# Keys turned by quadrants from head to head, a mask of 16 small tiles, half of a low part on GpSimd, and an earlier turn of h's second tile

## The diff under test

1. Scores: `k_sb` holds each group's keys twice in a row (256 columns), and head j of a group takes them beginning at column 128 - 32 j, so that the keys of head j come out turned round by j quadrants of the output partitions. The mask, which was four bf16 products of 128 x 128 by 128 x 512 per group in two pairs, becomes 16 bf16 products of 32 x 32 by 32 x 512 per group, all after the second half of the exponentials. ScalarE's copies of the keys write 256 columns instead of 128, and one new copy of 128 x 1024 makes `ctx_twice`.
2. Values: to have the values turned in the same way, they are computed as 4 x 4 products 128 columns wide (before: 4 x 2 products 256 columns wide), with turned `ctx_twice`; the columns of `wv` are put in another order on the host.
3. The low part of the second half of `wp` is computed by GpSimd ahead of the gather of adapter 3, and no longer by VectorE behind the maxima of group 1.
4. `transpose_h(1)` stands within `adapt_0`, ahead of its last block, and no longer behind it.
5. Four products of the identity with itself into an unused part of a bank stand ahead of `turn(3)`.

```diff
--- before.py
+++ after.py
@@ -16,6 +16,7 @@
 EPS = 1e-5
 WARM_UP, WARM_UP_X = 14, 8
 BLOCK = 32
+FILL = 4
 CENTRED_BY_ACT = (1, 2, 3)
 
 
@@ -75,9 +76,12 @@
 
         adapter = [sb(f"adapter{k}", [P, KB * C], F32)[:] for k in range(NK - 1)]
         adapter.append(adapter[1])
-        k_sb = sb("k_sb", [P, GROUPS, M], F32)
+
+        k_sb = sb("k_sb", [P, GROUPS, 2 * M], F32)
         q_sb = sb("q_sb", [P, 2, TOK], F32)
         v_sb = sb("v_sb", [P, C], F32)
+
+        ctx_twice = sb("ctx_twice", [P, KB, 2 * M], F32)
         probs = [sb(f"probs{i}", [P, HG, TOK], F32) for i in range(2)]
 
         PROBS = (probs[0][:], probs[1][:], second_sb[:].rearrange("p (h n) -> p h n", h=HG), probs3[:])
@@ -163,7 +167,7 @@
         xn_a, xn_v, xt_mm = (sem(n) for n in ("xn_a", "xn_v", "xt_mm"))
         mean_ready, h_ready, ht_mm, ht_hi_ready, ht_lo_ready = (sem(n) for n in ("mean_ready", "h_ready", "ht_mm", "ht_hi_ready", "ht_lo_ready"))
 
-        k_mm, k_ready, v_mm, v_ready = (sem(n) for n in ("k_mm", "k_ready", "v_mm", "v_ready"))
+        k_mm, k_ready, ctx_twice_ready, v_mm, v_ready = (sem(n) for n in ("k_mm", "k_ready", "ctx_twice_ready", "v_mm", "v_ready"))
         q0_mm, q0_ready, q_mm, q_ready = (sem(n) for n in ("q0_mm", "q0_ready", "q_mm", "q_ready"))
         wq0_hi_ready, wq0_lo_ready = sem("wq0_hi_ready"), sem("wq0_lo_ready")
         xt_hi_ready, xt_lo_ready, wq_hi_ready, wq_lo_ready = (
@@ -262,6 +266,9 @@
             pool.wait_ge(tanh_ready, 1)
             nc.gpsimd.tensor_scalar(bias_p[:], bias_p[:], tanh_g[:, 0:1], 0.0, ALU.mult, ALU.add).then_inc(bias_p_ready, 1)
 
+            pool.wait_ge(res_ready, T)
+            pool.wait_ge(wp_hi_ready, 2)
+            nc.gpsimd.tensor_tensor(wp_lo[:, 2:4, :], wp_sb[:, 2:4, :], wp_hi[:, 2:4, :].bitcast(F32), ALU.subtract).then_inc(wp_lo_ready, 1)
             for k in range(3, NK):
                 pool.wait_ge(w_in[k - 3], 16)
                 load_adapter(k)
@@ -357,7 +364,7 @@
 
             def keep_k(g):
                 act.wait_ge(k_mm, g + 1)
-                nc.scalar.copy(k_sb[:, g, :], K_BANK[g]).then_inc(k_ready, 1)
+                nc.scalar.copy(k_sb[:, g, :].rearrange("p (i n) -> p i n", i=2), K_BANK[g].unsqueeze(1).to_broadcast([P, 2, M])).then_inc(k_ready, 1)
 
             act.wait_ge(small_in, 16)
             nc.scalar.activation(tanh_g[:], consts[:, GATE:GATE + 2], ACT.Tanh).then_inc(tanh_ready, 1)
@@ -374,6 +381,8 @@
             high_queries(second_sb[:, 3 * KB * P:4 * KB * P], (1,), second_in)
             keep_q0(1)
             high_queries(third_sb[:], (2, 3), third_in)
+            nc.scalar.copy(ctx_twice[:].rearrange("p k (i n) -> p k i n", i=2),
+                           ctx_t.unsqueeze(2).to_broadcast([P, KB, 2, M])).then_inc(ctx_twice_ready, 1)
 
             def high_projection(i):
                 act.wait_ge(wp_in, 16)
@@ -589,7 +598,6 @@
                 nc.vector.tensor_tensor(x_sb[:, t, :], x_sb[:, t, :], bias_p[:], ALU.add).then_inc(res_ready, 1)
             quarter_maxima(1)
             maxima(1)
-            low_projection(1)
             add_adapter(1, 0)
             add_adapter(1, 1)
             add_adapter(2, 0)
@@ -714,18 +722,24 @@
                         last.then_inc(q_mm, 1)
 
             def values(k, halves):
+
                 if k == 0:
                     pe.wait_ge(wv_in, 16)
                     pe.wait_ge(k_ready, 3)
+                    pe.wait_ge(ctx_twice_ready, 1)
                 for i in halves:
-                    last = mm(b7[:, half(i)], ctx_t[:, k, :], wv_sb[:, k, half(i)], start=(k == 0 and i == 0), stop=(k == KB - 1),
-                              skip_group_check=True)
+                    for j in (2 * i, 2 * i + 1):
+                        last = mm(b7[:, tile(j)], ctx_twice[:, k, M - D * j:2 * M - D * j], wv_sb[:, k, tile(j)],
+                                  start=(k == 0 and j == 0), stop=(k == KB - 1), skip_group_check=True)
                 if k == KB - 1 and 1 in halves:
                     last.then_inc(v_mm, 1)
 
-            def masks(heads):
-                for j in heads:
-                    mm(sc[:, j, :], eye_bf[:], mask_bf[:], start=True, stop=False, skip_group_check=True)
+
+            def add_masks():
+                for j in range(HG):
+                    for q in range(HG):
+                        mm(sc[rows((q + j) % HG), j, :], eye_bf[rows(q), rows(q)], mask_bf[rows(q), :], start=True, stop=False,
+                           skip_group_check=True)
 
             def scores(g):
                 if g == 0:
@@ -735,7 +749,7 @@
                     pe.wait_ge(q_ready, g)
                     pe.wait_ge(k_ready, g + 1)
                 for j in range(HG):
-                    last = mm(sc[:, j, :], k_sb[rows(j), g, :], q_sb[rows(j), g % 2, :], start=False, stop=True,
+                    last = mm(sc[:, j, :], k_sb[rows(j), g, M - D * j:2 * M - D * j], q_sb[rows(j), g % 2, :], start=False, stop=True,
                               skip_group_check=True)
                 last.then_inc(s_mm, 1)
 
@@ -763,7 +777,7 @@
                 if g == 3:
                     pe.wait_ge(exp_ready, 8)
                 for j in range(HG):
-                    at = D * (HG * g + j)
+                    at = P * j + D * g
                     last = mm(O_BANK[g][rows(j), :], v_sb[:, at:at + D], PROBS[g][:, j, :], start=True, stop=True,
                               skip_group_check=True)
                 last.then_inc(num_mm, 1)
@@ -821,9 +835,8 @@
             transpose_x(0)
             pe.wait_ge(mask_ready, 1)
             pe.wait_ge(eye_ready, 1)
-            masks((0, 1))
+            add_masks()
             transpose_x(1)
-            masks((2, 3))
             pe.wait_ge(first_in, 16)
             pe.wait_ge(zero_ready, 1)
             keys(0)
@@ -842,11 +855,9 @@
             subtract_maxima(0)
             keys(2)
             keys(3, (0, 1))
-            pe.wait_ge(exp_ready, 1)
-            masks((0, 1))
             keys(3, (2, 3))
             pe.wait_ge(exp_ready, 2)
-            masks((2, 3))
+            add_masks()
             scores(1)
 
             queries(2, range(11))
@@ -856,11 +867,9 @@
             subtract_maxima(1)
             values(1, (0, 1))
             values(2, (0,))
-            pe.wait_ge(exp_ready, 3)
-            masks((0, 1))
             values(2, (1,))
             pe.wait_ge(exp_ready, 4)
-            masks((2, 3))
+            add_masks()
             scores(2)
 
             values(3, (0, 1))
@@ -870,10 +879,8 @@
             subtract_maxima(2)
             sums(0, ALL)
             numerators(0)
-            pe.wait_ge(exp_ready, 5)
-            masks((0, 1))
             pe.wait_ge(exp_ready, 6)
-            masks((2, 3))
+            add_masks()
             scores(3)
 
             pe.wait_ge(q_ready, GROUPS - 1)
@@ -881,6 +888,8 @@
             pe.wait_ge(mix_cols_ready, 1)
             mm(b4[:], mix_cols[:], b_rows[:], start=True, stop=True).then_inc(bias_mm, 1)
             sums(1, ALL)
+            for _ in range(FILL):
+                mm(b5[:, 3 * P:4 * P], eye, eye, start=True, stop=True)
             turn(3)
             numerators(1)
             subtract_maxima(3)
@@ -938,6 +947,8 @@
                 for k in range(KB):
                     if k % 2 == 0:
                         pe.wait_ge(w_ready, k // 2 + 1)
+                    if k == KB - 1:
+                        transpose_h(1)
                     last = mm(FFN_BANK[0], probs[1][:, 0, k * P:k * P + P], four(adapter[0])[:, k, :], start=(k == 0), stop=(k == KB - 1))
                 last.then_inc(ffn_mm, 1)
 
@@ -946,7 +957,6 @@
             project(3, 2, LOW)
             project(3, 3, HIGH)
             adapt_0()
-            transpose_h(1)
             project(3, 3, LOW)
             for t in range(1, T - 1):
                 adapt(t, t, slice(0, C), (0, 2))
@@ -995,7 +1005,8 @@
     shared = {
         'second': np.concatenate([group(wkv, 1), group(wkv, 2), group(wkv, 3), group(wq, 1)], 1),
         'third': np.concatenate([group(wq, 2), group(wq, 3)], 1),
-        'wv': rows_over_partitions(wkv[:, C:]),
+
+        'wv': rows_over_partitions(wkv[:, C:].reshape(C, -1, HG, D).transpose(0, 2, 1, 3).reshape(C, C)),
         'wproj': rows_over_partitions(inputs['L0_xattn_Wproj']),
         'bproj': np.ascontiguousarray(inputs['L0_xattn_bproj']),
         'ffn_w': np.ascontiguousarray(w.reshape(-1, C, KB, P).transpose(0, 3, 2, 1)).reshape(-1, KB * C),
```

## The program it belongs to

```python
def _L0_xattn_ref(x, context, mask, Wq, Wkv, Wproj, bproj):
    B, N, C = x.shape                      # 2, 2048, 512
    M, H = context.shape[1], NUM_HEADS     # 128, 16
    d = C // H                             # 32
    q = (x @ Wq).reshape(B, N, H, d).transpose(0, 2, 1, 3)
    kv = (context @ Wkv).reshape(B, M, 2, H, d)
    k = kv[:, :, 0].transpose(0, 2, 1, 3)
    v = kv[:, :, 1].transpose(0, 2, 1, 3)
    attn = jnp.einsum('bhnd,bhmd->bhnm', q, k) * d ** (-0.5)
    attn = jnp.where(mask[:, None, :, :], neg, attn)
    attn = softmax1(attn)                  # softmax with one extra column of zeros
    out = jnp.einsum('bhnm,bhmd->bhnd', attn, v)
    return out.transpose(0, 2, 1, 3).reshape(B, N, C) @ Wproj + bproj

def _L0_ffn_ref(x, W, b, ids, weights):    # 8 adapters of 32, each 512 x 512
    out = jnp.einsum('k,kod,bsd->bso', weights, W[ids], x)
    return out + jnp.einsum('k,ko->o', weights, b[ids])

x = x + jnp.tanh(g_xattn[0]) * _L0_xattn_ref(_layernorm(x), ctx_1024, mask, Wq, Wkv, Wproj, bproj)
x = x + jnp.tanh(g_ffn[0]) * _L0_ffn_ref(_layernorm(x), W, b, ids, weights)
```

## Where the time went without the edit

| What | us |
|---|---|
| median of three executions | 83.88 |
| the profiled execution's own time | 84.08 |
| its span (slowest core, core 2) | 82.2 |
| spans of the eight cores | 80.6 to 82.2 |
| TensorE matmul busy, 398 instructions | 74.5 (91%) |
| VectorE busy | 64.2 (78%) |
| ScalarE busy | 39.4 (48%) |
| GpSimd busy | 35.9 (44%) |
| chain that ended last: TensorE, DMA, VectorE, ScalarE | 42%, 21%, 14%, 5% of the span |

### One profiled run, no edit

The page is one execution under the profiler, slowest core; times in us unless marked ns, Lnnn a source line. Parts: engine busy times, 40 slices in busy tenths (PEclk is TensorE's granted clock), DMA queues, the critical chain, the costliest instruction groups (busy, mean ns, idle before and its releaser), DMA issues.

```text
span 82.2 us, 1116 instructions; the slowest of 8 cores (80.6 to 82.2 us)
## 1 busy us (share of the span) xinstructions
PE 74.5 (91%) x398; PEld 48.4 (59%) x400; DVE 64.2 (78%) x106; ACT 39.4 (48%) x55; POOL 35.9 (44%) x41
## 2 busy tenths in 40 slices
PE   2999889979998999999999699999999997999960
PEld 2777559937775586556423111488688444867850
DVE  2008995829799779997999799999879998976640
ACT  4100774760299585509766519950800955062000
POOL 2007850187500136544440696998190000399700
PEclk9999999999999999999999999999999999999999
DMA  0899999999999999979999950069900000000651
GB/s 8 205 237 301 283 291 303 313 333 379 319 319 331 322 344 303 327 291 343 279 299 295 363 203 4 0 126 193 191 0 0 0 0 0 0 8 0 255 191 64
DMA packets 3493, 16.49 MB, mean 201 GB/s; under 512 B 408, under 2 KB 792, under 8 KB 2080
## 3 DMA queue, kind: packets, MB, share of 16 engines
q0 software_dynamic: 1472, 9.45, 38.0%
q1 hardware_dynamic: 1872, 6.82, 25.9%
q10 hardware_dynamic: 144, 0.15, 0.9%
HBM read 14.32 MB, written 1.05 MB: 187 GB/s over the span
## 4 chain that ended last, share of the span: by engine, by line
PE 42%; DMA 21%; DVE 14%; ACT 5%; issue 5%; SPq 5%; POOL 3%; POOLq 1%; DVEq 0%
DMA wp_sb<-in_wproj 21%; PE sc L802 7%; PE b L802 6%; PE b L711 5%; PE sc L941 4%; PE b L721 4%; PE b L929 3%; POOL x_sb L297 3%; DVE adapter L504 3%; DVE quarter_max L466 3%; PE sc L738 3%; ACT probs L354 2%; PE sc L728 2%; DVE shift_row L475 2%; DVE lo L518 1%
## 5 line engine op out<-in xcount | busy, mean ns | idle before, releaser
L229 POOL DMA_INDIRECT adapter<-in_ffn_w,w_index x8 | 10.2, 1270 | 18.2 <-DMA adapter<-in_ffn_w,w_index 13.2
L466 DVE TRANSPOSE_TENSOR_REDUCE quarter_max<-sc 128x64 f32<-128x2048 f32 x4 | 9.2, 2298 | 2.0 <-PE sc L738 2.0
L277 POOL TENSOR_TENSOR adapter<-adapter 128x1024 f32<-128x1024 f32 x3 | 7.1, 2379 | 6.0 <-ACT adapter L340 3.9
L297 POOL TENSOR_TENSOR x_sb<-x_sb,bias_f 128x512 f32<-128x512 f32 x4 | 5.1, 1289 | 9.4 <-DVE lo L518 9.4
L815 PE MATMUL b<-shift_row 128*128 128x512 f32 x22 | 7.8, 532 | 1.4 <-DVE shift_row L547 1.4
L340 ACT ACTIVATE adapter<-adapter,mix 128x2048 f32<-128x2048 f32 x3 | 6.0, 2007 | 5.1 <-DMA adapter<-in_ffn_w,w_index 5.1
L815 PEld LDWEIGHTS b<-shift_row 128*128 128x128 f32 x22 | 5.9, 273 | 3.0 <-DVE shift_row L547 1.4
L354 ACT ACTIVATE probs<-sc 128x1024 f32<-128x1024 f32 x6 | 5.8, 1026 | 3.5 <-PE sc L749 3.5
L504 DVE SCALAR_TENSOR_TENSOR adapter<-adapter,mix 128x1024 f32<-128x1024 f32 x6 | 7.3, 1272 | 0.0
L447 DVE BATCH_NORM_STATS2 bn<-x_sb 128x6 f32<-128x512 f32 x4 | 2.7, 686 | 4.8 <-DMA x_sb<-in_x 4.8
L738 PE MATMUL sc<-q_sb,k_sb 32*128 32x512 f32 x32 | 4.6, 640 | 0.5 <-issue 0.5
(11 more groups left out here) (136 smaller groups left out, 178.4 us busy)
## 6 DMA issues: line engine op xcount, KB each, us to landing
x_sb<-in_x SPq DMA_DIRECT2D x2, 512.0 KB, 6.3
second_sb<-in_second SPq DMA_DIRECT2D x1, 1024.0 KB, 12.9
wp_sb<-in_wproj SPq DMA_DIRECT2D x1, 1024.0 KB, 17.4
wv_sb<-in_wv SPq DMA_DIRECT2D x1, 1024.0 KB, 22.6
adapter<-adapter POOLq DMA_DIRECT2D x2, 512.0 KB, 5.5
first_sb<-in_first SPq DMA_DIRECT2D x1, 768.0 KB, 10.1
out<-x_sb SPq DMA_DIRECT2D x3, 256.0 KB, 2.3
third_sb<-in_third SPq DMA_DIRECT2D x1, 512.0 KB, 13.8
```

Source lines behind the costliest of these rows:

```text
L229: nc.gpsimd.indirect_dma_start(out=adapter[k], out_offset=None, in_=ffn_w, in_offset=bass.IndirectOffsetOnAxis(ap=w_index[:, k:k + 1], axi ...
L277: nc.gpsimd.tensor_tensor(adapter[3][:, columns_of(i)], adapter[3][:, columns_of(i)], adapter[k][:, columns_of(i)], ALU.add).then_inc(pool ...
L297: nc.gpsimd.tensor_tensor(x_sb[:, t, :], x_sb[:, t, :], bias_f[:], ALU.add).then_inc(x1b_ready, 1)
L466: nc.vector.tensor_reduce(quarter_max[:, :, 0:TB], sc[:].rearrange("p h (b i) -> p h b i", i=BLOCK), AX.X, ALU.max, apply_transpose=True). ...
```

## On the chip

The edit cost 0.83% of the run time.

The changed kernel took a median of 85.04 us against 83.93 us for the kernel before, 17 executions of each. The ratio is 1.0083, with a 95% interval of 1.005 to 1.0117: slower by about 0.7 us. The forecast was 83.2 us. (The ratio leaves out executions more than 1.5% above the fastest of their kernel, the medians do not, which is why the medians lie further apart than the ratio.)

A forecast was written before the change was run, and what follows sets the result against it. TensorE was taken to bound the kernel where the change acts, in turn with VectorE. Gains of 0.25 + 0.4 = about 0.65 us off 83.88 us gave 83.2 us, in a range of 82.6 to 83.9 us.

The forecast's parts named there:

- The step that failed: GpSimd's new piece delays the gather of adapter 3 by about 1 us; two others are under way, so counted as nothing.
- The mask: Sixteen small tiles behind the second half of the exponentials overlap in different quadrants: 0.5 us a group instead of 0.86 us.
- What reached the end of the stage: Around group 2, maxima can follow the scores at once; TensorE's remaining values and queries let only about 0.25 us through.
- VectorE's relief: VectorE loses 1.18 us of low part ahead of the maxima of group 2, which can then follow the scores at once.
- 0.25 us at the scores: Groups 2 and 3 gain some 0.25 us each at the scores; group 1 gains nothing.
- The values: The values products on TensorE keep their columns, so their cost change is counted as 0.
- The wider key copy: The wider key copy costs about 0.1 us ahead of the first exponentials.
- The second tile of h: Turned ahead of adapt_0's last block, its copy is ready when adapt_0 ends, removing idle time: 0.3 to 0.45 us.
- strongest way to the slow side: Small tiles don't overlap, three groups pay 0.3 us each, narrower values cost more: 84.4 us; slower by over 0.5%: chance 0.14.

## Afterwards

### Why the prediction was wrong

The forecast was 83.2 us, 0.8% faster than 83.88 us; measured was 0.8% slower (ratio 1.0083, 1.005 to 1.0117).

**The step that failed.** The prediction said that GpSimd's new piece "holds the gather of adapter 3 back by about 1 us, but two others are under way then, so I count nothing". That was wrong twice. The piece takes 2.41 us and began at 27.02 us, just as adapter 0 landed (by 27.16 us), so gather 3 was issued 2.4 us after its release. On the slowest core before, gather 3 had come 12.3 us behind gather 0, against which 13.6 us now would be 1.3 us late; but over the eight cores the median before was 12.0 us, so the usual delay is 1.6 us. The larger miss is the price of nothing. Two transfers under way did not keep the DMA engines busy: their share between 30 and 34 us, 0.89 to 1.06 before, fell to as little as 0.48. And adapter 4 came late, by the issue that waits for it a median of 25.2 us behind gather 0, where it had been 23.8 us. That the hole in the transfers is what made adapter 4 late is inferred and not shown by itself; that the piece on GpSimd ahead of gather 3 made it late is shown by the runs that follow.

**The main cause of the outcome.** VectorE adds adapter 4 ahead of the maxima of group 3 and takes its work in order, so it stood idle for 2.10 us on the slowest core (0 to 1.78 us on the others; no such wait in any core before), and everything behind it moved by as much: on that core the stretch from the maxima of group 2 to those of group 3 grew from 8.53 to 10.77 us. With the low part put back on VectorE and all the rest of the change kept, the kernel took 83.53 us against 84.35 us, ratio 0.992; with the low part moved to GpSimd alone, and nothing else changed, it took 85.38 us against 84.35 us, ratio 1.0095. With the piece on GpSimd but behind the issue of gather 3, it took 84.42 us, ratio 0.9989 (0.993 to 1.0049): over half of the loss is gone. Gather 4 then had to wait for the piece, and two cores still waited 1.18 and 1.46 us for adapter 4; what the rest of the loss comes from stays open.

**Not through ScalarE.** In the changed kernel TensorE waited 1.25 us for the copy of v, behind ScalarE's own wait for adapter 3. Taking that wait away by another order on ScalarE gave no gain (86.80 us against 84.35 us, with falls of the clock in it that are told of below). The firmer sign is the distance between the maxima of groups 2 and 3: with either order it was 8.65 to 8.68 us plus VectorE's wait for adapter 4.

**The mask.** Forecast: 0.5 us a group instead of 0.86 us. Measured: 0.37 us (33.25 to 33.62 us), better than forecast. The Trainium skill's page "TensorEngine Tiling (Array Packing)", section "Key Properties", says that different tiles can load and multiply in parallel; by that rule the trace agrees: a small product took 0.385 us from its start to its end, as long as a 128 x 128 one of the same 512 columns before (0.379 us), and all sixteen together took 0.44 us, so that they had all started within about 0.06 us.

**What reached the end of the stage.** Forecast: 0.25 us from mask and VectorE's relief together. Measured between the maxima of groups 1 and 2: 8.60 us before, 7.96 us after, so 0.64 us. The term was too small, and the runs show how it is made up (medians of the eight cores): with the turned keys and without VectorE's relief the distance was 8.53 us, with the relief alone 8.34 us, with both 7.97 us. Together they give more than their sum of 0.07 and 0.26 us; that each by itself soon meets the other engine is the likely reason. At group 3 the prediction told of 0.25 us at the scores too, and nothing came there: with the low part back on VectorE the distance from the maxima of group 2 was 8.52 us on core 4, and 8.53 us before.

**The small terms.** The values, counted at nothing, were right (4.30 us before, 4.26 us after). The wider key copy was put at 0.1 us and then left out of the sum; between the maxima of groups 0 and 1, where the first exponentials stand, core 4 took 8.53 us before and 8.49 us after, so it did not show there.

**The second tile of h.** Forecast: 0.3 to 0.45 us. Measured from adapt_0 to the last addition: 14.94 us before, 14.51 us after, so 0.43 us. This step held.

**What was named as the strongest way to the slow side**, small tiles that do not overlap, did not occur; the way that did stood in the prediction only as a delay that costs nothing. With the low part back on VectorE the ratio was 0.992 (0.9878 to 0.9963), the very figure that was forecast, and that is luck in part: that kernel lacks VectorE's relief, and on core 4 it gained 0.06 us at group 2 and 0.43 us at the end, where 0.25 and 0.4 us had been forecast.

### What to carry to other kernels

An engine that issues transfers can be on the critical path at the moments at which it issues them, however idle it is between (GpSimd was busy 44% of the span here): before work is given to it, look up when the next issue is released, on every core, and see that the work ends by then. Where a program lets only a few transfers be under way, here three, look at what a late issue leaves of them: the share of the DMA engines, 0.89 to 1.06 before, was 0.48 to 0.99 behind the late issue. And a gain is worth nothing if the next item in an engine's order waits for data: look not only for what the faster engine does next but for when the input of that comes.

### What the runs showed that was not expected

TensorE's clock fell to its lower level (granted 0.50, 1.2 GHz) after waits of 0.8 to 1.3 us in the middle of an otherwise busy kernel. In the changed kernel core 3 had idled 0.39 us ahead of the mask and then 0.79 us ahead of the sums of group 1; these are the stretches behind it:

```profile
43.00:45.00 2.00, 1.35 (x8) 0.23 (x8) 1.93 (x4) 2.00 (x2) 0.07 (x1) 0.66 1.01 270
45.00:47.00 2.00, 2.00 (x11) 1.48 (x8) 0.97 (x1) 0.33 (x1) 2.00 (x1) 0.50 0.91 332
```

On that core adapt_0 began 21.10 us behind the maxima of group 3, on the seven cores at full clock there 19.93 to 19.98 us: the fall cost between 1.1 and 1.2 us. With the other order on ScalarE the same happened on three cores, after waits of 1.10, 1.27 and 1.20 us ahead of the sums of group 1, and cost 0.65 to 1.05 us. Yet waits of 1.25 and 1.55 us on cores 4 and 0 of the changed kernel, ahead of the first sums, left the clock at full speed, and so did waits of 0.87 and 0.98 us ahead of the sums of group 1 in the kernel with GpSimd's piece behind the issue of gather 3. So the length of a wait by itself does not decide, and what does stays open here. The Trainium skill's page "TensorE: Matmul & The Clock Gate", section "HAM oscillation — how this bites in real kernels", tells of matmuls that start cold behind a wait for a transfer; the trace agrees that products can start at the lower clock behind a wait, here one for VectorE of 0.79 us, VectorE having itself waited 1.40 us for adapter 4. The four filling products of the change stand behind the sums of group 1, so they come after the wait that mattered.

Such falls are not rare with the late adapter. In seven of the 17 executions of the changed kernel the slowest core shows a mean granted clock of 0.96 to 0.98 (core 3 above has 0.974), and these took 85.04 to 86.84 us, where the other ten took 84.07 to 85.11 us. In the four executions with the low part back on VectorE no core is below 0.994. That the late adapter brings the falls about is likely by this and not shown.
